# A two-layer graph network on one core: the edges ordered by source in four passes, not three, and the set-up in a new order

## The chip, the cores and the metric

The kernel runs on one core of a Trainium2 chip. The metric is the device time of one execution in microseconds (us), the median of several runs. The engines are TensorE (PE, with its weight load PEld), VectorE (DVE), ScalarE (ACT), GpSimd (POOL) and SyncE (SP), which here only issues transfers and hands on semaphores.

## The reference, cut to what matters

There are 12500 nodes with 128 features and 212500 directed edges, sorted by their target; each has a source and one of nine types. Both layers are a normalisation, a sum over edges and a dense part:

```python
h = jnp.maximum(_layernorm(x, axis=-1), 0.0)
# layer 0
msg = h[src] @ W_msg.T + b_msg + edge_embed[edge_type]
x = x + gru_cell(segment_sum(msg, dst, 12500), h, W_ih, W_hh, b_ih, b_hh)
h = jnp.maximum(_layernorm(x, axis=-1), 0.0)
# layer 1 (edge_index = (src, dst): rows of dst are summed by src)
agg = segment_sum(h[dst], src, 12500)
h = ((1 + eps) * h + agg) @ W1.T + b1
x = x + relu(batchnorm(h)) @ W2.T + b2
```

## The kernel before, in words

Edges stand in 1664 **tiles** of 128, nodes in 98 **blocks** of 128. Since edges are sorted by target, a **step** is a tile against one block of targets, and 1758 steps cover all. 16 steps are a **chunk**, two chunks a **pair** (55 pairs), four tiles or steps a **group** (416 groups of tiles).

*Set-up* (to about 145 us). Node rows are normalised in 14 turns of 7 blocks (VectorE `norm_stats`, `norm_scale`; ACT L747; TensorE), multiplied with W_msg and written to `msg_table`. From turn DIG_AT on a turn also makes one of 13 pieces of digit one-hots (`digit_fields` L1111 to L1114, `digit_onehots` L982 and L985), from which TensorE counts, for each **pass** (a range of tiles, PASSES), how many of its edges have their source in each block. SP loads the x of turn i + 4 only behind the write of the table of turn i - 1 (L434 to L447). Then the fields of the edges are transposed (L1577, copied by ACT L786), the start of each block in each pass is computed (L1163 to L1188), and tables of keys and source blocks are made (L1189 to L1194). ACT clears Y, the sums (L795 to L798), then banks of PSUM. When VectorE has made the first one-hots it lets SP go (`lastrow_set`, L1258). SP then writes pads into the rows of chunks that no edge will fill (L459), waits for them, and begins its **relays** (L476): one for each group of gathered tiles, which gives the tiles to TensorE (`tiles_in`) and a ring slot back to POOL (`slot_free`). To the relays of the first NPASS x 98 groups two pads at a block's end are tied (L469).

*Layer 0* (to about 2250 us). POOL gathers the message rows of each tile by indirect transfer (L678), four a group, into a ring of eight groups. TensorE sums them by one-hots of the target (L1617), adds the types (L1631, L1639), and VectorE adds the banks into Y (L1246). In the same loop the rank of every edge in the order by source is found (L1233, L1237). Behind it VectorE makes the positions and, in `sum_blocks` (L1264), the table of blocks for the sums of layer 1. The cell and the second normalisation follow (to about 2446 us).

*Layer 1, picks* (to about 4634 us). For each step a one-hot (VectorE L1389) picks the rows of h for the tile's edges (TensorE L1748), ACT moves them into the ring with their key (L889, L891), and POOL scatters them to `rows_by_src` in HBM (L708), each to its place in the order by source. One pass fills one stretch of chunks there. The ring holds eight groups, 32 tiles.

*Layer 1, sums.* As soon as all tiles of a pass have landed (`landed`, L549), its chunks can be loaded (L554, 1088 KB each, two buffers) and summed: key one-hots on VectorE (L1397), TensorE (L1763), an addition into Y (L1407). `pick_phases` plans this by hand: for each pass but the last the pair at which its sums start and how many chunks a pair takes (SUM_RATE). Picks and sums then stand in one order on every engine, group by group (`picks_and_sums` on PE L1733 and DVE L1409, `feed` on SP L562). Before, the plan has no sums up to pair 32, four a pair in pairs 32 to 46 and three in 47 (63 chunks of pass 0), then six a pair in 48 to 53 and three in 54 (39 chunks of pass 1). The 23 chunks of the last pass are summed behind the last scatter, in a stage of their own (`layer1_sum`, L1787), then the dense part and the output follow.

## Time and profile before

| | |
|---|---|
| time before, median of 3 runs | 4821.97 us (4818.87 to 4826.31) |
| the profiled execution's own time | 4818.48 us |
| its span in the profile | 4816.1 us |
| busy: PE, PEld | 3113.9 us (65%), 2574.1 us (53%) |
| busy: DVE, ACT | 2705.4 us (56%), 1585.2 us (33%) |
| busy: POOL | 3378.7 us (70%) |
| scatters L708, gathers L678 | 1664 each, 1654.8 and 1584.9 us busy |

Busy time says which engine does much; the chain of work that ended last says which one set the end. A group of instructions has its busy time, the mean of one, and the idle time of the engine just before it with what ended that ("issue" is time in which the profile shows nothing waited for). In a timeline a row is start, duration, engine, line, operation, and in brackets the idle time ahead of it with its releaser.

### The profile page before, as it was taken

How to read it: one execution, taken by the hardware profiler on the slowest of the kernel's cores; microseconds unless marked ns; L12 is line 12 of the kernel's file. 1: busy time of each engine (PE TensorE's matmuls, PEld its weight loads, DVE VectorE, ACT ScalarE, POOL GpSimd, SP SyncE). 2: the span in 40 equal slices, each digit the busy share in tenths (PEclk: the TensorE clock that was granted, in tenths of full speed). 3: DMA queues.
4: the chain of work that ended last, by engine and by line, in shares of the span. 5: the costliest groups of instructions: out<-in, count | busy, mean ns of one | idle time of the engine just before them, and what ended most of it. 6: DMA issues, size and time to landing. Idle time of an engine off the chain costs nothing.

```text
span 4816.1 us, 81761 instructions
## 1 busy us (share of the span) xinstructions
PE 3113.9 (65%) x17495; PEld 2574.1 (53%) x17496; DVE 2705.4 (56%) x4814; ACT 1585.2 (33%) x3268; POOL 3378.7 (70%) x3536
## 2 busy tenths in 40 slices
PE   4577777777777777767944444444446777777767
PEld 3455555555555555555733333333336676767756
DVE  7787777777777777765741111111104655656657
ACT  4433333333333333333442222222222222222246
POOL 1577777777777777775257777777777777777763
PEclk9665555655555555556965555555557888888989
DMA  5332333333333222111222222222224555555565
GB/s 153 97 83 80 80 81 80 80 81 81 81 81 80 69 53 53 52 53 48 79 87 81 85 82 81 81 81 86 81 81 168 190 189 190 190 200 201 198 211 166
DMA packets 316378, 514.30 MB, mean 107 GB/s; under 512 B 73398, under 2 KB 231785, under 8 KB 300237
## 3 DMA queue, kind: packets, MB, share of 16 engines
q1 hardware_dynamic: 209293, 286.59, 18.3%
q0 software_dynamic: 106944, 226.05, 15.8%
q8 instruction: 62, 1.02, 0.1%
q14 instruction: 79, 0.65, 0.0%
HBM read 331.72 MB, written 180.64 MB: 106 GB/s over the span
## 4 chain that ended last, share of the span: by engine, by line
POOL 61%; issue 24%; PE 5%; DVE 3%; DMA 3%; ACT 1%; POOLq 1%; SPq 1%; DVEq 0%; ACTq 0%
POOL sb_ring L678 31%; POOL rows_by_src L708 30%; PE ps L1787 2%; PE ps L1763 1%; DMA sb_stepE<-rows_by_src 1%; PE ps L1748 1%; DMA rows_by_src<-sb_cf 1%; DVE sb_Y L1407 1%; DMA rows_by_src<-sb_ring,sb_idxslot 1%; PE ps L1807 0%; PE ps L1799 0%; POOL sb_oh L693 0%; PE ps L1760 0%; DVE sb_stepE L982 0%; SPq L466 0%
## 5 line engine op out<-in xcount | busy, mean ns | idle before, releaser
L708 POOL DMA_INDIRECT rows_by_src<-sb_ring,sb_idxslot x1664 | 1654.8, 994 | 549.8 <-issue 501.6
L678 POOL DMA_INDIRECT sb_ring<-msg_table,sb_idxslot x1664 | 1584.9, 952 | 513.9 <-issue 503.9
L1748 PE MATMUL ps<-sb_H,sb_oh 128*128 x3520 | 742.6, 379 | 852.2 <-ACT ps L883 696.8
L1748 PEld LDWEIGHTS ps<-sb_H,sb_oh 128*128 128x128 f32 x3520 | 644.9, 275 | 946.3 <-issue 945.9
L1617 PE MATMUL ps<-sb_ring,sb_oh 128*128 x3520 | 875.1, 422 | 379.3 <-SPq L480 306.1
L1617 PEld LDWEIGHTS ps<-sb_ring,sb_oh 128*128 128x128 f32 x3520 | 747.4, 309 | 467.8 <-issue 456.0
L1389 DVE TENSOR_SCALAR sb_oh<-sb_oh,sb_cf 128x512 f32<-128x512 bf16 x440 | 220.6, 503 | 1028.2 <-PE ps L1748 1028.2
L807 ACT CAST sb_counts<-ps 54x512 bf16<-54x512 f32 x440 | 254.8, 579 | 1303.5 <-PE ps L1631 1297.5
L889 ACT CAST sb_ring<-sb_skeyE 128x4 f32 (+1 forms) x416 | 82.1, 197 | 1429.7 <-DMA rows_by_src<-sb_ring,sb_idxslot 1422.0
L1246 DVE TENSOR_TENSOR sb_Y<-sb_Y,ps 128x512 f32 x440 | 301.4, 685 | 329.8 <-PE ps L1639 324.5
L1631 PE MATMUL ps<-sb_oh,sb_toh 128*54 128x128 bf16 x1760 | 309.5, 295 | 213.3 <-issue 198.6
L1407 DVE TENSOR_TENSOR sb_Y<-sb_Y,ps 128x512 f32 x408 | 278.8, 683 | 170.0 <-PE ps L1763 152.2
L1233 DVE TENSOR_TENSOR sb_ranked<-ps,sb_blk1h 128x396 f32<-128x396 f32 x416 | 236.6, 569 | 208.8 <-PE ps L316 196.6
L1631 PEld LDWEIGHTS ps<-sb_oh,sb_toh 128*54 128x54 bf16 x1760 | 170.3, 135 | 342.5 <-issue 300.0
L1214 DVE TENSOR_REDUCE sb_blks<-sb_blk1h 128x99 bf16<-128x396 bf16 x417 | 339.4, 814 | 0.0
L891 ACT COPY sb_ring<-ps 128x512 f32<-128x512 f32 x416 | 241.3, 580 | 194.5 <-PE ps L1748 194.5
L1763 PEld LDWEIGHTS ps<-sb_stepE 128*128 128x128 f32 x1632 | 266.1, 234 | 3.0
L1763 PE MATMUL ps<-sb_stepE 128*128 128x128 f32 x1632 | 267.0, 318 | 0.0
L802 ACT CAST ps<-sb_zeros_b 54x512 f32<-54x512 bf16 x442 | 257.3, 582 | 14.0
L814 ACT CAST ps<-sb_zeros_b 128x512 f32<-128x512 bf16 x438 | 252.9, 577 | 12.6 <-DVE sb_Y L1246 12.6
L1639 PE MATMUL ps<-sb_emb_b,sb_counts 54*128 54x128 bf16 x1760 | 250.7, 290 | 4.3 <-ACT sb_counts L807 4.3
L1397 DVE TENSOR_TENSOR sb_stepE<-sb_stepE,sb_cf 128x512 f32<-128x512 f32 x204 | 137.6, 692 | 203.0 <-PE ps L1763 116.8
(237 smaller groups left out, 4032.0 us busy)
## 6 DMA issues: line engine op xcount, KB each, us to landing
sb_stepE<-rows_by_src SPq DMA_DIRECT2D x114, 1088.0 KB
sb_oh<-step_targets SPq DMA_DIRECT2D x110, 512.0 KB
rows_by_src<-sb_cf SPq DMA_DIRECT2D x588, 68.0 KB
sb_ring<-msg_table,sb_idxslot POOLq DMA_INDIRECT x1664
rows_by_src<-sb_ring,sb_idxslot POOLq DMA_INDIRECT x1664
sb_ring<-rows_by_src SPq DMA_DIRECT2D x11, 1088.0 KB, 5.1
msg_table<-sb_oh SPq DMA_DIRECT2D x14, 448.0 KB, 3.2
sb_oh<-in_x SPq DMA_DIRECT2D x49, 128.0 KB, 2.1
```

The source lines that it names most:

```text
L678: pool.indirect_dma_start(out=ring[:, r * G + q, 0:F], out_offset=None, in_=table_d[:, :], in_offset=bass.IndirectOffsetOnAxis(ap=idxslot[ ...
L708: pool.indirect_dma_start(out=rows_d[:, :], out_offset=bass.IndirectOffsetOnAxis(ap=idxslot[:, h, g * G + q:g * G + q + 1], axis=0), in_=r ...
L802: return nc.scalar.copy(bank(5 + k)[0:TROWS, :], zeros_b[0:TROWS, :])
L807: nc.scalar.copy(counts[:, k, :], bank(5 + k)[0:TROWS, :]).then_inc(S("counts_moved"), 1)
L814: nc.scalar.copy(bank(1 + (g + 2) % G), zeros_b[:, :]).then_inc(S("agg_zero"), 1)
L1214: vs.tensor_reduce(blks[:, slot, :], own_blocks(slot).rearrange("p q b -> p b q"), axis=AX.X, op=ALU.add) \
L1246: vs.tensor_tensor(yb, yb, bank(1 + g), ALU.add).then_inc(S("agg_added"), 1)
L1407: vs.tensor_tensor(yb, yb, bank(GPC + g), ALU.add).then_inc(S("bank_free"), 1)
L1617: mm(o, oh[:, k, s, :], ringf[:, ds(tile, F)], start=False, stop=True, skip_group_check=True)
L1631: m = mm(o, type_cols(k, s, q * HALVES // G), ohb[:, k, s, 1:2 * P:2], start=False, stop=True, skip_group_check=True)
L1748: m = mm(picked_ps[:, ds(slot, P)], pick[g][:, q * P:(q + 1) * P], H[:, ds(off, P)], start=False, stop=True, skip_group_check=True)
L1763: m = mm(o, srows[h][:, g * G + q, 0:F], skeys[g][:, q * P:(q + 1) * P], start=q == 0, stop=True, skip_group_check=True)
```

## The change

Passes are 384, 640, 384 and 256 tiles where they were 896, 512 and 256. The chunks of the passes are 31, 47, 31 and 23 (132) where they were 63, 39 and 23 (125). The plan of picks and sums becomes: four chunks a pair in pairs 25 to 31 and three in 32; none in 33 to 35; four in 36 to 46 and three in 47; four in 48 to 52, six in 53, five in 54. SUM_RATE may now hold several rates for a pass. The tables over NPASS grow by a pass. `sum_blocks` works in two cuts, as its buffer would not hold 17 columns of steps at once. In the set-up the digit pieces start at turn 6, the tables of keys and source blocks are made before the starts of blocks, and ACT clears Y behind the banks. In front of the last stage two waits are added, and starts of passes 2 and 3 stand in another bank.

```diff
@@ -61,7 +61,7 @@
 DPIECE = P
 DPIECES = COLS // DPIECE
 DROWS, DW = DCOLS * NHI, DCOLS * NLO
-DIG_AT = 3
+DIG_AT = 6
 NG = 2
 GW = NG * P
 TURNS = BLOCKS // NG
@@ -73,8 +73,8 @@
 WTURNS = -(-NPAD // WIDE)
 WSLOTS = 4
 FINW = NPAD // FIN
-PASSES = (896, 512, 256)
-SUM_RATE = (4, 6)
+PASSES = (384, 640, 384, 256)
+SUM_RATE = (((PAIRS, 4),), ((PAIRS, 4),), ((5, 4), (2, 6)))
 NPASS = len(PASSES)
 PADS = EPAD - E
 USED = [n + BLOCKS for n in PASSES[:-1]] + [(PASSES[-1] * P - PADS) // P + BLOCKS]
@@ -99,16 +99,19 @@
     plan, at = [(0, 1, None, 0, 0), (1, turns, None, 0, 0), (turns, turns + 1, None, 0, 0)], turns + 1
     for z in range(NPASS - 1):
         a = -(-(-(-(TILES_BY[z] + BLOCKS) // CH)) // 2)
-        assert at <= a
         plan.append((at, a, None, 0, 0))
-        s, n, rate = FIRST_C[z], SCHUNKS[z], SUM_RATE[z]
-        plan.append((a, a + 1, s, rate, rate))
-        full = n // rate
-        plan.append((a + 1, a + full, s + rate, rate, rate))
-        at = a + full
-        if n % rate:
-            plan.append((at, at + 1, s + full * rate, n % rate, rate))
-            at += 1
+        at, s, end = max(a, at), FIRST_C[z], FIRST_C[z + 1]
+        for pairs, rate in SUM_RATE[z]:
+            full = min(pairs, (end - s) // rate)
+            lone = int(s == FIRST_C[z])
+            if lone:
+                plan.append((at, at + 1, s, rate, rate))
+            plan.append((at + lone, at + full, s + lone * rate, rate, rate))
+            at, s = at + full, s + full * rate
+            if full < pairs and s < end:
+                plan.append((at, at + 1, s, end - s, rate))
+                at, s = at + 1, end
+        assert s == end
     assert at <= PAIRS
     plan.append((at, PAIRS, None, 0, 0))
     return [p for p in plan if p[1] > p[0]]
@@ -792,11 +795,6 @@
                                zeros_b[:, :].unsqueeze(1).to_broadcast([P, m // 512, 512]))
                 return nc.scalar.copy(Y[:, a + m:b], zeros_b[:, 0:b - a - m])
 
-            zero_y(3 * SW, Y.shape[1])
-            act.wait_ge(S("fields_read"), 1)
-            act.wait_ge(S("loc_out"), 16)
-            zero_y(0, 3 * SW).then_inc(S("y_zero"), 1)
-
 
             def zero_counts(k):
                 return nc.scalar.copy(bank(5 + k)[0:TROWS, :], zeros_b[0:TROWS, :])
@@ -818,6 +816,12 @@
                 zero_counts(k).then_inc(S("counts_zero"), 1)
             for g in range(G):
                 nc.scalar.copy(bank(1 + g), zeros_b[:, :]).then_inc(S("agg_zero"), 1)
+
+            zero_y(3 * SW, Y.shape[1])
+            act.wait_ge(S("fields_read"), 1)
+            act.wait_ge(S("loc_out"), 16)
+            zero_y(0, 3 * SW).then_inc(S("y_zero"), 1)
+
             for g in range(GPC):
                 move_counts(g, g % 2)
                 if g >= 2:
@@ -1157,13 +1161,19 @@
             vs.tensor_copy(lastf[:, 3:4], LOC[:, 0:1]).then_inc(S("field"), 1)
             vs.tensor_copy(fld[1].bitcast(bf16)[:, 0:SW], LOC).then_inc(S("loc_ready"), 1)
 
+            tmp = fldi[2][:, 0:TILES]
+            vs.memset(sblkE[:, TILES:TILES + G], 0.0)
+            link(vs.tensor_scalar(tmp, srcI, 7, None, ALU.logical_shift_right))
+            link(vs.tensor_copy(sblkE[:, 0:TILES], tmp))
+            link(vs.tensor_scalar(tmp, srcI, P - 1, None, ALU.bitwise_and))
+            link(vs.tensor_copy(skeyE[:, :], tmp))
 
             dve.wait_ge(S("starts_ps_s"), 1)
             dve.wait_ge(S("fields_moved"), 8)
-            early = NPASS - 1
-            starts, firsts = fldi[1][:, 896:896 + NPASS * NBK], fld[1][:, 1200:1200 + NPASS * NBK]
+            early = 2
+            starts, firsts = fldi[1][:, 896:896 + NPASS * NBK], fld[1][:, 1300:1300 + NPASS * NBK]
             vs.tensor_copy(starts[:, 0:early * NBK], bank(7)[:, 256:256 + early * NBK])
-            link(vs.tensor_copy(starts[:, early * NBK:], bank(3)[:, 256:256 + NBK]))
+            link(vs.tensor_copy(starts[:, early * NBK:], bank(3)[:, 256:256 + (NPASS - early) * NBK]))
             link(vs.tensor_scalar(starts, starts, 7, None, ALU.logical_shift_right))
             firsts3 = firsts.rearrange("p (z b) -> p z b", b=NBK)
             link(vs.tensor_tensor(firsts3, starts.rearrange("p (z b) -> p z b", b=NBK),
@@ -1186,12 +1196,6 @@
             link(vs.tensor_scalar(low, lastv, CH - 1, None, ALU.bitwise_and))
             link(vs.tensor_scalar(lastv, lastv, 4, 11, ALU.logical_shift_right, ALU.logical_shift_left))
             link(vs.tensor_tensor(lastv, lastv, low, ALU.bitwise_or))
-            tmp = fldi[2][:, 0:TILES]
-            vs.memset(sblkE[:, TILES:TILES + G], 0.0)
-            link(vs.tensor_scalar(tmp, srcI, 7, None, ALU.logical_shift_right))
-            link(vs.tensor_copy(sblkE[:, 0:TILES], tmp))
-            link(vs.tensor_scalar(tmp, srcI, P - 1, None, ALU.bitwise_and))
-            link(vs.tensor_copy(skeyE[:, :], tmp))
             nc.vector.sem_inc(S("fields_read"), 1)
 
 
@@ -1263,13 +1267,16 @@
                     layer0(j, k)
             def sum_blocks():
 
-                tmp = digits.bitcast(bf16)[:, 0:SS * (BLOCKS - 1)].rearrange("p (s b) -> p s b", s=SS)
+                cuts = (0, SS // 2, SS)
                 vs.tensor_scalar(step_at, const("step"), float(P), None, ALU.mult)
                 link(vs.tensor_copy(bstep_s, const("done")))
                 for z in range(NPASS):
-                    link(vs.tensor_tensor(tmp, step_at.unsqueeze(2).to_broadcast([P, SS, BLOCKS - 1]),
-                                          base_s[:, z, 1:BLOCKS].unsqueeze(1).to_broadcast([P, SS, BLOCKS - 1]), ALU.is_ge))
-                    link(vs.tensor_reduce(part_s, tmp, axis=AX.X, op=ALU.add))
+                    for a, b in zip(cuts, cuts[1:]):
+                        tmp = digits.bitcast(bf16)[:, 0:(b - a) * (BLOCKS - 1)].rearrange("p (s b) -> p s b", s=b - a)
+                        link(vs.tensor_tensor(tmp, step_at[:, a:b].unsqueeze(2).to_broadcast([P, b - a, BLOCKS - 1]),
+                                              base_s[:, z, 1:BLOCKS].unsqueeze(1).to_broadcast([P, b - a, BLOCKS - 1]),
+                                              ALU.is_ge))
+                        link(vs.tensor_reduce(part_s[:, a:b], tmp, axis=AX.X, op=ALU.add))
                     link(vs.tensor_tensor(bstep_s, bstep_s, part_s, ALU.add))
                 vs.tensor_scalar(boff_s, bstep_s, float(P), None, ALU.mult).then_inc(S("src_tables"), 1)
 
@@ -1463,6 +1470,7 @@
                     add_b2(j - 1, r)
 
             dve.wait_ge(S("picked"), GROUPS)
+            dve.wait_ge(S("sum_done"), (OV + 2) * GPC)
             nc.vector.sem_inc(S("bank_free"), 2 * GPC)
             for piece in range(V_PIECES):
                 key_onehots(0, 0, 0, piece)
@@ -1566,7 +1574,7 @@
                 if f == 1:
                     pe.wait_ge(S("src_counted"), 1)
                     for z in range(NPASS):
-                        o = bank(7)[:, 256 + z * NBK:256 + (z + 1) * NBK] if z < NPASS - 1 else bank(3)[:, 256:256 + NBK]
+                        o = bank(7 if z < 2 else 3)[:, 256 + z % 2 * NBK:256 + (z % 2 + 1) * NBK]
                         m = mm(o, digits[0:DROWS, D_COL + z:D_COL + z + 1].to_broadcast([DROWS, P]),
                                const("before")[0:DROWS, 0:NBK], start=True, stop=True)
                     m.then_inc(S("starts_ps_s"), 1)
@@ -1788,6 +1796,7 @@
                     m.then_inc(S("sum_done"), 1)
 
             pe.wait_ge(S("bank_clear"), TGROUPS + GPC)
+            pe.wait_ge(S("bank_free"), OV * GPC)
             nc.tensor.sem_inc(S("sum_done"), 2 * GPC)
             sum_loop(pe, layer1_sum)
```

## Rows read from the trace of the kernel before

**Rows 1.** The page: span; chain that ended last, by engine and by line.
```profile
span 4816.1 us, 81761 instructions
...
POOL 61%; issue 24%; PE 5%; DVE 3%; DMA 3%; ACT 1%; POOLq 1%; SPq 1%; DVEq 0%; ACTq 0%
```

**Rows 2.** Groups by line, POOL, 1000 to 1400 us: count, busy, mean ns, idle before.
```profile
L678 POOL DMA_INDIRECT sb_ring<-msg_table,sb_idxslot x321 | 303.0, 944 | 97.5 <-issue 97.5
```

**Rows 3.** The same view of 1800 to 2100 us.
```profile
L678 POOL DMA_INDIRECT sb_ring<-msg_table,sb_idxslot x241 | 227.4, 944 | 73.2 <-issue 73.2
```

**Rows 4.** The same view of 2700 to 3000 us.
```profile
L708 POOL DMA_INDIRECT rows_by_src<-sb_ring,sb_idxslot x236 | 228.2, 967 | 71.7 <-issue 71.7
```

**Rows 5.** The same view of 3800 to 4200 us.
```profile
L708 POOL DMA_INDIRECT rows_by_src<-sb_ring,sb_idxslot x302 | 308.4, 1021 | 91.7 <-issue 90.8 <-ACT sb_ring L891 0.9
```

**Rows 6.** The same view of 4480 to 4650 us.
```profile
L708 POOL DMA_INDIRECT rows_by_src<-sb_ring,sb_idxslot x105 | 108.4, 1032 | 46.8 <-issue 30.7 <-ACT sb_ring L891 16.2
```

**Rows 7.** Windows of L1389, three stretches: length, busy (count), granted clock, DMA share.
```profile
2694.00:3465.00 771.00, 79.61 (x160) 0.51 0.24 82
3722.50:4242.90 520.40, 53.21 (x104) 0.87 0.54 190
4280.00:4583.40 303.40, 25.00 (x48) 0.90 0.59 207
```

**Rows 8.** Waits of ACT, 3722 to 4242 us: total, times, longest.
```profile
ACT sb_ring L889 <- DMA rows_by_src<-sb_ring,sb_idxslot: 392.6, 95, 8.6
```

**Rows 9.** Waits of ACT, 4280 to 4583 us.
```profile
ACT sb_ring L891 <- PE ps L1748: 158.6, 33, 9.9
```

**Rows 10.** Timeline of DVE, 4290 to 4300 us.
```profile
4297.51 0.69 DVE L1397 TENSOR_TENSOR sb_stepE<-sb_stepE,sb_cf 128x512 f32<-128x512 f32 x1 [4.43 <-DMA sb_stepE<-rows_by_src]
```

**Rows 11.** Timeline of POOL, 4290 to 4300 us.
```profile
4297.73 1.30 POOL L708 DMA_INDIRECT rows_by_src<-sb_ring,sb_idxslot  x1 [0.30 <-issue]
```

**Rows 12.** Groups by line, POOL, 3600 to 3700 us.
```profile
L708 POOL DMA_INDIRECT rows_by_src<-sb_ring,sb_idxslot x77 | 77.3, 1004 | 23.3 <-issue 22.7 <-ACT sb_ring L891 0.6
```

**Rows 13.** Timeline of DVE, 50 to 180 us: start, us, line, operation, [idle before <-releaser].
```profile
64.75 1.03 DVE L1111 TENSOR_SCALAR sb_Y<-sb_Y 128x1664 int32<-128x1664 int32 x1 [12.31 <-DMA sb_Y<-packed_edges]
...
71.94 0.20 DVE L973 RECIPROCAL sb_smalls<-sb_smalls 128x7 f32<-128x7 f32 x1
...
74.43 1.86 DVE L982 TENSOR_TENSOR sb_stepE<-sb_Y,sb_iota_b 128x1664 bf16<-128x1664 bf16 x1
...
130.70 1.89 DVE L982 TENSOR_TENSOR sb_stepE<-sb_Y,sb_iota_b 128x1664 bf16<-128x1664 bf16 x1 [2.99 <-PE ps L1544]
...
155.87 0.36 DVE L1165 CAST sb_Y<-ps 128x198 int32<-128x198 f32 x1 [3.85 <-ACT sb_stepE L786]
...
163.19 1.03 DVE L1191 TENSOR_SCALAR sb_Y<-sb_stepE 128x1664 int32<-128x1664 int32 x1
```

**Rows 14.** Timeline of ACT, 160 to 180 us: clearing of Y.
```profile
163.53 6.18 ACT L791 CAST sb_Y<-sb_zeros_b 128x7168 f32<-128x7168 bf16 x1
```

**Rows 15.** Timeline of DVE, 185 to 190 us: first addition into Y.
```profile
189.01 0.69 DVE L1246 TENSOR_TENSOR sb_Y<-sb_Y,ps 128x512 f32 x1 [9.53 <-PE ps L1639]
```

**Rows 16.** Timeline of SP, 170 to 190 us: pads of unused rows.
```profile
171.99 6.68 SPq L459 DMA_DIRECT2D rows_by_src<-sb_cf  x4
```

**Rows 17.** Chain that ended last, 170 to 200 us, in order of time.
```profile
177.29 8.72 DMA rows_by_src<-sb_cf
```

**Rows 18.** Timeline of POOL, 190 to 200 us: the 33rd gather.
```profile
199.24 0.94 POOL L678 DMA_INDIRECT sb_ring<-msg_table,sb_idxslot  x1 [8.00 <-SPq L484]
```

**Rows 19.** Timeline of DVE, 2216 to 2250 us: sum_blocks, then the last additions.
```profile
2217.18 1.77 DVE L1270 TENSOR_TENSOR sb_ranked<-sb_smalls,sb_base_s 128x1552 bf16<-128x1552 f32 x1
...
2221.01 1.77 DVE L1270 TENSOR_TENSOR sb_ranked<-sb_smalls,sb_base_s 128x1552 bf16<-128x1552 f32 x1
...
2239.05 0.69 DVE L1246 TENSOR_TENSOR sb_Y<-sb_Y,ps 128x512 f32 x1 [3.28 <-PE ps L1639]
```

**Rows 20.** Timeline of POOL, end of the scatters.
```profile
4633.02 0.97 POOL L708 DMA_INDIRECT rows_by_src<-sb_ring,sb_idxslot  x1 [0.30 <-issue]
```

## The prediction, made before the changed kernel was run

> **What bounds the kernel now.** I read the chain that ended last first: 61% of the span is GpSimd (POOL) and 24% is "issue", which here is the gap between two of its indirect transfers; every other engine has 5% or less [rows 1]. The reader is to see two long runs of 1664 transfers each, gathers (L678) and then scatters (L708), with a short cell stage between them and a last stage of 182 us behind them. So the second view is POOL's groups by line, in stretches. A gather takes 0.944 us plus 0.30 of issue, 321 in 400 us, and it does so with pads being written and without them [rows 2, 3]. A scatter comes every 300/236 = 1.271 us while no sums run beside it [rows 4] and every 400/302 = 1.325 us beside four sums a pair [rows 5]. In neither stretch does POOL wait for anybody to speak of (0.9 us). At the end it does: 16.2 us for ACT's filling of a ring slot [rows 6]. That wait is what the change can take away; nearly all else on POOL's path stays.
>
> Why it waits is in the third view, the pick one-hots of VectorE (L1389, eight a pair). Twenty pairs without sums take 771/20 = 38.6 us, thirteen with four sums 520.4/13 = 40.0 us, both the pace of POOL (a pair holds 32 x 1664/1758 = 30.3 tiles, and 30.3 x 1.271 = 38.5, x 1.325 = 40.1). Six pairs with six sums take 303.4/6 = 50.6 us [rows 7]. So at four sums POOL is the bound and ACT waits for scatters to land, 392.6 us of 520 [rows 8]; at six the picks are, and ACT waits for TensorE instead, 158.6 us [rows 9]. The 10.5 us by which each of the six pairs is late eat the lead of the picks, up to 32 tiles in the ring, first, and only the rest reaches POOL as the 16.2 us.
>
> **The change part by part.** The own time of the profiled execution is 4818.48 us (span 4816.1 and 2.4 around it). The median of the runs, 4821.97, lies 3.5 above it.
>
> *Sums in the last pairs.* Before, pairs 48 to 54 carry 39 sums: six pairs of six and one of three. After, the second piece ends earlier and these pairs carry 4 x 5, 6 and 5 = 31. Pairs 48 to 52 then go at POOL's 40 us and only 53 and 54 at some 50. Their lateness, about 10.5 us and, with five sums, 8, is 19 us; the start of the third piece at pair 48 may add some 10. With a lead of 32 tiles or 32 x 1.325 = 42 us, POOL need not wait: -16.2 us. Bounds: -17 (all waits, with a part of the 0.9) and -8 if half of them stay.
>
> *Sums in all.* Passes of 384, 640, 384 and 256 tiles need 31 + 47 + 31 + 23 = 132 chunks where 63 + 39 + 23 = 125 were. The last part stays at 23, so the last stage is unchanged, and 109 sums go beside scatters where 102 did. A sum costs POOL (1.325 - 1.271) x 30.3 / 4 = 0.41 us [rows 4, 5], so seven cost +2.8 us (0 to +5). They lie beside picks in pairs 25 to 32, which ran without. These pairs hold 31 sums at four a pair, so they keep POOL's pace as rows 7 has it for four.
>
> What a sum does to a scatter is to be seen in one place: a scatter begun beside two additions and one-hots of VectorE takes 1.30 us, not 0.97 [rows 10, 11]. The Trainium skill (SBUF — State Buffer, "Who interferes with whom") has it that a tensor_tensor with both inputs in SBUF, as L1397, contends with GpSimd's reads and not with its writes, and infers that descriptor generation needs the write side; an addition with one input in PSUM, as L1407, would not contend at all. By that rule the seven sums would cost nothing and the sum below would be 2.8 us lower. The trace speaks for the cost, which the sum keeps.
>
> *Starts of pieces.* There are three (pairs 25, 36, 48) where there were two. A start takes VectorE's lead of one chunk over TensorE, some 20 us, not POOL's time: POOL waited 0.6 us over the start at pair 32 [rows 12]. For pass 1, SP waits (L551) until tile 1024 has landed. At pair 36 the picks are at tile 1152 x 1664/1758 - 2 = 1088, 64 ahead. The picks lead the scatters by some 40 tiles (the ring's 32 and two groups in PSUM), so tile 1024 was issued some 24 tiles or 30 us earlier. I take +0.5 (0 to +4).
>
> *The set-up, digits.* VectorE idles 12.31 us until the packed edges are back [rows 13]. With DIG_AT 6 three norm turns (71.94 to 74.43, 2.5 us each) go in there, but the digit fields then begin behind them. The third of them needs a load of x that SP issues only behind the table write of its turn before. I estimate the fields at 70 rather than 64.75, so 7.5 - 5.3 = 2 us are won, and 1 more because less of TensorE's work ends behind the digits (2.99 us of waiting at 130.70 [rows 13]): -3 (0 to -5) for the start of the gathers and for all that follows on VectorE.
>
> *The set-up, block and key tables.* The four operations from 163.19 on, 4.3 us with their memset, are moved to where VectorE idles 3.85 us for ACT [rows 13], so -3.85. The fourth pass adds a step of every loop over NPASS: two more one-partition pairs and a third more in the rest, +1.5. So VectorE lets SP go (lastrow_set) 5.5 us earlier (2 to 8). ACT's clearing of Y goes behind the clearing of banks. It is 12,800 columns, some 11 us at the 6.18 us of its first 7168 [rows 14]. It is covered: begun at some 164 as before it ends by 176, and the first addition into Y comes at 189 [rows 15]. Without that cover it would cost the 11.
>
> *Pads.* What SP is then let go for grows: five transfers for unused rows, not four. The four take 6.68 us to issue and the last lands at 186.0, 14.0 us after the first was issued [rows 16, 17], for 46 rows of each partition; with 60 the same rate gives 18.3 us, +4.3 (bounds: +1.7 for one more issue alone, +5). Queued behind them on SP are the relays that hand tiles to TensorE and slots back to POOL. POOL stands 8.00 us before the 33rd gather until SP gives the first slot, at 199.24 [rows 18]. So the earlier start of gathers is worth nothing by itself (the wait is 3 us longer); what counts is SP's path, -5.5 + 4.3 = -1.2 us (-6 to +3). The 98 further pairs of pads run in the relays of groups 294 to 391. They cost nothing while a relay with its pads is shorter than POOL's four gathers, and the rate with and without pads is the same, 0.80 and 0.80 a us [rows 2, 3].
>
> *Tables of sums.* `sum_blocks` takes 3.84 us a pass, three times [rows 19]; at 17 columns in two cuts four take some 16.3, +4.8 us of VectorE between additions of layer 0. Behind it VectorE waits 3.28 us for TensorE [rows 19], so there is cover; the rest is caught up against POOL, whose last gather is at 2244. I take +1 (0 to +5).
>
> *The end.* The last stage begins when the last scatter, issued at 4633.02 [rows 20], has landed. It stays 182 us, and both added waits (sum_done and bank_free, in front of the last stage) ask for what is done by then: 0.
>
> Sum: -16.2 + 2.8 + 0.5 - 1.2 + 1 = -13.1, so 4805.4 us for the profiled execution; with the 3.5 of the median, **4809 us**.
>
> **The rivals.** *A, forecast:* 4804 to 4812.
>
> *B, more is won.* The fifth transfer costs only its issue (1.7) so that SP's path is 4 us shorter, and the seven sums, in pairs with air on every engine, cost nothing: -16.2 - 4 + 0.5 + 1 = -18.7, **4803**; down to 4797. For it: in pairs 25 to 32 no other engine is near its bound. Against it: the last of the four lands 8.7 us after its issue [rows 17], which looks like transfer, not issue.
>
> *C, no change.* The ring's lead is not full when pair 53 begins, since the start at pair 48 has taken from it, and half of the 16.2 us stays; or the lead is spent elsewhere. Then -8 + 2.8 + 1 + 1 + 0 = -3, **4819** (4812.5 to 4831). For it: the third piece still starts at pair 48, with six pairs behind it in which to recover. It is also the outcome if the change does not do what it says: the plan still puts six and five sums in the last two pairs.
>
> *D, slower.* The lead is gone at pair 53. Pair 54 now has five sums, not three, and they are worked off at 50.6/6 = 8.4 us each [rows 7]. If fewer than 10 tiles of lead are left at pair 53, the two more sums lie behind the last scatter, in front of the last stage: +16.8 in place of the gain, +2.8 + 1 - 1.2, together +19, **4841**. It decides from pairs 48 to 52 taking over 46 us each. Against it: at four sums a pair ACT has waited for scatters in three quarters of the time [rows 8], so TensorE catches up.
>
> **How the numbers follow.** A 0.42, B 0.19, C 0.32, D 0.07. About 0.2% or 9.6 us can be told from no change: below 4812.3 is faster (A nearly all, B), above 4831.6 slower. Faster 0.60, within 0.33, slower 0.07. The range goes from 4799, within B, to 4825, well into C.
>
> **What would show it.** Right: no POOL wait for ACT at L708 over 2 us in the last 200 us; pairs 48 to 52 at 40 us; POOL's 33rd gather at about 198; 0.41 us a sum from pair 25 on, where a pair takes 40 and not 38.5 us; the last scatter about 13 us earlier and 182 us behind it. Wrong: a wait of SP for landed tiles at pair 36 that reaches POOL; gathers slower than 1.247 us between 1700 and 2100 us, where pads are new; the 33rd gather later than 199; sums of pair 54 behind the last scatter.

## The result and the profile after

The changed kernel takes 4811.67 us, median of 16 runs (4806.76 to 4814.41), beside 4822.75 us for the kernel before on the same chip (16 runs, 4818.87 to 4828.70): ratio 0.9974, interval 0.9967 to 0.9982, or 11 us less. The profiled execution took 4806.39 us, 12.1 less than the one before had; its span is 4804.3 us [before: rows 1]. In the code the lines have moved: L708 is now L711, L678 is L681, L1389 is L1396, L891 is L895.

The page: span; chain by engine; the two groups of transfers (busy, mean ns, idle before them).

```profile
span 4804.3 us, 83981 instructions
...
POOL 65%; issue 24%; PE 3%; DMA 2%; DVE 2%; ACT 1%; POOLq 1%; SPq 1%; ACTq 0%; DVEq 0%
...
L711 POOL DMA_INDIRECT rows_by_src<-sb_ring,sb_idxslot x1664 | 1658.1, 996 | 534.8 <-issue 501.1
L681 POOL DMA_INDIRECT sb_ring<-msg_table,sb_idxslot x1664 | 1584.0, 952 | 519.8 <-issue 503.6
```

The kernel is bound as before, by POOL and the gaps between its transfers. POOL holds four points more of the chain: before, the chain of 4280 to 4640 us ran back through sums and picks (18% of it was L708), and now it stays on the scatters (67% is L711). Groups by line of POOL, 4400 to 4640 us, the place of [rows 6]:

```profile
L711 POOL DMA_INDIRECT rows_by_src<-sb_ring,sb_idxslot x168 | 171.7, 1022 | 51.2 <-issue 50.0 <-ACT sb_ring L895 1.2
```

Where 16.2 us were waited for ACT, 1.2 are left, and no single wait at a scatter in the whole stage is above 0.3 us (the waits of POOL, 2500 to 4640 us):

```profile
POOL rows_by_src L711 <- issue: 490.8, 1615, 0.3
...
POOL rows_by_src L711 <- ACT sb_ring L895: 4.0, 13, 0.3
```

The same view of 1800 to 2100 us and 2700 to 3000 us [rows 3, 4] and of 3850 to 4250 us [rows 5] has no new price: a gather 944 ns, a scatter 968 without sums and 1016 beside them.

```profile
L681 POOL DMA_INDIRECT sb_ring<-msg_table,sb_idxslot x240 | 226.5, 944 | 72.9 <-issue 72.9
...
L711 POOL DMA_INDIRECT rows_by_src<-sb_ring,sb_idxslot x236 | 228.5, 968 | 71.7 <-issue 71.7
...
L711 POOL DMA_INDIRECT rows_by_src<-sb_ring,sb_idxslot x303 | 307.9, 1016 | 92.0 <-issue 91.1 <-ACT sb_ring L895 0.9
```

Timeline of POOL: the first gather, the 33rd with the wait ahead of it in brackets [rows 18], and the last scatter [rows 20].

```profile
138.37 1.51 POOL L681 DMA_INDIRECT sb_ring<-msg_table,sb_idxslot  x1 [0.78 <-POOL sb_idxslot L671]
...
200.09 0.94 POOL L681 DMA_INDIRECT sb_ring<-msg_table,sb_idxslot  x1 [13.96 <-SPq L487]
...
4621.45 0.97 POOL L711 DMA_INDIRECT rows_by_src<-sb_ring,sb_idxslot  x1 [0.30 <-issue]
```

I read each kernel by four events on POOL: the 33rd gather, the last gather, the first and the last scatter (starts, us). "Scatters" is the difference of the last two. The labels below "after" are the experiments of the next section.

```
kernel           33rd gather  last gather  first scatter  last scatter  scatters   span
before             199.24       2243.96      2453.79        4633.02     2179.2    4816.1
after              200.09       2244.06      2453.52        4621.45     2167.9    4804.3
setup_only         192.62       2235.96      2445.33        4626.03     2180.7    4810.1
passes_only        206.48       2250.12      2460.16        4627.98     2167.8    4811.5
late_pads          (no wait)    2230.69      2440.22        4609.67     2169.5    4793.5
late_dig3          (no wait)    2233.72      2442.79        4614.09     2171.3    4796.9
four_sixes         200.59       2244.66      2457.70        4628.71     2171.0    4811.7
mid_sixes          202.62       2246.59      2456.57        4650.33     2193.8    4833.0
no_key_onehots     200.25       2244.33      2454.28        4583.07     2128.8    4765.7
no_sum_adds        201.52       2249.24      2459.27        4640.31     2181.0    4823.9
scalar_keys          -          2230.76      2441.39        4582.52     2141.1    4765.2
scalar_keys_f32      -          2232.60      2442.64        4585.27     2142.6    4767.8
```

The whole gain lies in the scatters, 11.3 us. Up to the first of them the two kernels are 0.3 us apart, and 182.9 us of the span lie behind the start of the last (183.1 before). That hides two things of some size which cancel in the set-up. Timeline of VectorE [rows 13]: the digit fields behind the norm turns, the first one-hots, and the step behind the digits, which before began at 134.78.

```profile
69.85 1.00 DVE L1115 TENSOR_SCALAR sb_Y<-sb_Y 128x1664 int32<-128x1664 int32 x1
...
74.06 1.89 DVE L986 TENSOR_TENSOR sb_stepE<-sb_Y,sb_iota_b 128x1664 bf16<-128x1664 bf16 x1
...
130.73 0.42 DVE L1133 TENSOR_TENSOR sb_ranked<-ps,sb_cf 104x256 f32<-104x256 f32 x1 [1.69 <-PE ps L1552]
```

The digits and all behind them come 4.1 us sooner, SP is let go for the pads at 166.25 and not at 171.99, and yet the 33rd gather is 0.85 us later. Timeline of SP [rows 16] and the chain of 160 to 205 us in order of time [rows 17], in which each SPq row is one issue and the last row is the last transfer, from its issue to its landing:

```profile
166.25 12.13 SPq L462 DMA_DIRECT2D rows_by_src<-sb_cf  x5
```

```profile
166.25 0.38 SPq L462
166.67 1.55 SPq L462
168.26 4.09 SPq L462
172.39 4.56 SPq L462
176.99 10.24 DMA rows_by_src<-sb_cf
```

The same chain in the kernel before, ahead of [rows 17]:

```profile
171.99 0.38 SPq L459
172.41 1.29 SPq L459
173.75 3.50 SPq L459
```

Five transfers take SP 12.13 us to issue where four took 6.68, and the last lands at 187.2, 21.0 us after the first was begun, where it was 14.0. Of the 7.0 us more, 5.5 are issue: the third and the fourth take 4.09 and 4.56 us, where before the third took 3.50. The last one of all takes 1.4 in both.

### The profile page after: what moved, and what is told of

The parts are those of the page before. It is cut to its first block, busy times and chain, and to the rows that moved or that the text cites. A ratio compares the mean times of both kernels' runs of the same rounds, so it can differ in the third digit from the quotient of the medians.

```text
span 4804.3 us, 83981 instructions
## 1 busy us (share of the span) xinstructions
PE 3129.6 (65%) x17753; PEld 2592.4 (54%) x17754; DVE 2749.1 (57%) x4884; ACT 1581.7 (33%) x3268; POOL 3379.6 (70%) x3536
## 4 chain that ended last, share of the span: by engine, by line
POOL 65%; issue 24%; PE 3%; DMA 2%; DVE 2%; ACT 1%; POOLq 1%; SPq 1%; ACTq 0%; DVEq 0%
POOL rows_by_src L711 33%; POOL sb_ring L681 31%; PE ps L1795 2%; DMA rows_by_src<-sb_ring,sb_idxslot 1%; DMA rows_by_src<-sb_cf 1%; PE ps L1816 0%; PE ps L1808 0%; POOL sb_oh L696 0%; DVE sb_stepE L986 0%; DVE sb_smalls L965 0%; POOLq L164 0%; DVE sb_stepE L989 0%; SPq L469 0%; SPq L462 0%; POOLq L160 0%
## 5 line engine op out<-in xcount | busy, mean ns | idle before, releaser
L711 POOL DMA_INDIRECT rows_by_src<-sb_ring,sb_idxslot x1664 | 1658.1, 996 | 534.8 <-issue 501.1
L681 POOL DMA_INDIRECT sb_ring<-msg_table,sb_idxslot x1664 | 1584.0, 952 | 519.8 <-issue 503.6
L1756 PE MATMUL ps<-sb_H,sb_oh 128*128 x3520 | 720.8, 371 | 798.9 <-ACT ps L887 641.4
L1756 PEld LDWEIGHTS ps<-sb_H,sb_oh 128*128 128x128 f32 x3520 | 627.1, 268 | 888.1 <-issue 887.6
L1396 DVE TENSOR_SCALAR sb_oh<-sb_oh,sb_cf 128x512 f32<-128x512 bf16 x440 | 220.8, 503 | 881.3 <-PE ps L1756 881.3
L1250 DVE TENSOR_TENSOR sb_Y<-sb_Y,ps 128x512 f32 x440 | 301.5, 685 | 328.3 <-PE ps L1647 320.9
L1414 DVE TENSOR_TENSOR sb_Y<-sb_Y,ps 128x512 f32 x436 | 298.2, 684 | 263.1 <-PE ps L1771 254.4
L1771 PEld LDWEIGHTS ps<-sb_stepE 128*128 128x128 f32 x1744 | 284.7, 234 | 3.0
L1771 PE MATMUL ps<-sb_stepE 128*128 128x128 f32 x1744 | 286.1, 318 | 0.0
L812 ACT CAST ps<-sb_zeros_b 128x512 f32<-128x512 bf16 x438 | 252.9, 577 | 18.9 <-DVE sb_Y L1250 18.9
L887 ACT CAST ps<-sb_zeros_b 128x512 f32<-128x512 bf16 x420 | 247.2, 589 | 13.2
```

The source lines that it names most:

```text
L681: pool.indirect_dma_start(out=ring[:, r * G + q, 0:F], out_offset=None, in_=table_d[:, :], in_offset=bass.IndirectOffsetOnAxis(ap=idxslot[ ...
L711: pool.indirect_dma_start(out=rows_d[:, :], out_offset=bass.IndirectOffsetOnAxis(ap=idxslot[:, h, g * G + q:g * G + q + 1], axis=0), in_=r ...
L812: nc.scalar.copy(bank(1 + (g + 2) % G), zeros_b[:, :]).then_inc(S("agg_zero"), 1)
L1250: vs.tensor_tensor(yb, yb, bank(1 + g), ALU.add).then_inc(S("agg_added"), 1)
L1414: vs.tensor_tensor(yb, yb, bank(GPC + g), ALU.add).then_inc(S("bank_free"), 1)
L1756: m = mm(picked_ps[:, ds(slot, P)], pick[g][:, q * P:(q + 1) * P], H[:, ds(off, P)], start=False, stop=True, skip_group_check=True)
```

## The experiments

The edits are to the kernel after; those of 4, 9 and 10 are to the version of 3.

**1. The set-up's half alone (setup_only).**

```diff
-PASSES = (384, 640, 384, 256)
-SUM_RATE = (((PAIRS, 4),), ((PAIRS, 4),), ((5, 4), (2, 6)))
+PASSES = (896, 512, 256)
+SUM_RATE = (((PAIRS, 4),), ((PAIRS, 6),))
```

> The new order of the set-up alone, with the old three passes and the old plan of sums (four a pair, then six). The theory (the two halves of the change add up, and the set-up's own gain was swallowed by the fifth transfer of pads): the one-hots are ready 5 us earlier, four transfers land 14 us behind the first issue as before, so the 33rd gather is issued at 194 us (199.2 before, 200.1 in the changed kernel) and the span is 5 us shorter than before (ratio 0.9990). Rival (the transfers of pads run against POOL's own first gathers, which also start earlier, so that SP's path is not shortened): 33rd gather at 198 to 200, ratio 1.000. POOL's waits for ACT at the end stay 16 us in both.

Measured: 4813.48 us, ratio 0.9980 (0.9971 to 0.9990), a little more than was expected. The 33rd gather is 6.6 us earlier than before, with 5.72 us of waiting ahead of it; SP issues its four pads from 165.46 in 6.88 us. Of these, 8.5 us are still there at the first scatter, 7.0 at the last, 6.0 in the span. Waits of POOL, 4350 to 4630 us:

```profile
POOL rows_by_src L711 <- ACT sb_ring L895: 10.6, 5, 3.9
```

So waits at the end come with the old parts of 896, 512 and 256 and six sums a pair, though 10.6 us here and not the 16 expected.

**2. The parts alone (passes_only).** The set-up in the old order; Y is cleared ahead of the banks again, and the block and key tables stand behind the ranks, as before:

```diff
-DIG_AT = 6
+DIG_AT = 3
...
+            zero_y(3 * SW, Y.shape[1])
+            act.wait_ge(S("fields_read"), 1)
+            act.wait_ge(S("loc_out"), 16)
+            zero_y(0, 3 * SW).then_inc(S("y_zero"), 1)
...
-            vs.memset(sblkE[:, TILES:TILES + G], 0.0)
```

> The four passes and the new plan of sums alone, with the old order of the set-up. Theory: the waits of POOL at the end fall from 16 us to under 2, seven sums more cost 3 us; in the set-up the fifth transfer of pads and the fourth pass in VectorE's loops are now paid without the new order: 33rd gather at 206 us. Together -16 + 3 + 7 = -6 us, ratio 0.9988. Rival (the gain came from the order of the set-up and not from the plan): ratio 1.000 or above.

Measured: 4818.53 us, ratio 0.9991 (0.9981 to 1.0). The scatters take 2167.8 us, as in the kernel after, and POOL has no wait at the end; but the 33rd gather comes at 206.48, 7.2 us later than before, behind a wait of 17.27. The pads begin at 173.02 and the first pad of a block goes out at 194.69. The parts give 11.4 us in the scatters and take 6.4 in front of them; the set-up's new order gives 6.6 back. By the span the halves are worth 6.0 and 4.6 us, 10.6 together, where the whole is worth 11.8.

**3. The pads behind the relays (late_pads).** The transfers for unused rows are no longer in front of the first relay, but in the last groups of layer 0:

```diff
-            fixed = 0
-            for z in range(NPASS):
-                for c in range(USED[z] // CH, SCHUNKS[z]):
...
-            wait(sp, "pads_out", fixed)
...
+            unused = [(z, c) for z in range(NPASS) for c in range(USED[z] // CH, SCHUNKS[z])]
...
+                if r < len(unused):
+                    z, c = unused[r]
+                    q = max(0, USED[z] - c * CH)
+                    sp.wait_ge(S("pads_out"), padded * 32 + r * 16)
+                    sp.dma_start(rows_d.rearrange("(c p k) w -> c p k w", p=P, k=CH)[FIRST_C[z] + c][:, q:CH, :],
+                                 const("pad").unsqueeze(1).to_broadcast([P, CH - q, RW])).then_inc(S("pads_out"), 16)
```

> The changed kernel with the five transfers of pads for unused rows taken from in front of SP's first relay and issued one at a time in the relays of groups 392 to 396, behind all pads of blocks. Theory (SP's pads in front of the relays are what sets the 33rd gather, 200.1 us after 13.96 us of POOL waiting): relays begin at 166 instead of 187 us, the cover of ACT's clearing of Y (until 175.7) is gone and becomes the next wait, the first slot comes back at 182 to 186, POOL waits 0 to 2 us, and the kernel is 12 to 14 us faster than the changed one: ratio to before 0.9945. Rival (the first tiles would have landed and been summed no earlier, since the gathers and their landing are slow in the beginning, or SP's relays fall behind at groups 392 to 396 and POOL pays there): ratio 0.997.

Measured: 4795.21 us, ratio 0.9944 (0.9927 to 0.9960). Timeline of POOL, its wait for the first returned slot:

```profile
188.02 0.94 POOL L678 DMA_INDIRECT sb_ring<-msg_table,sb_idxslot  x1 [0.30 <-SPq L479]
```

The wait of 13.96 us is gone whole and the last gather is 13.4 us earlier. The five transfers now go out in five relays, spread over 22 us beside running gathers, and cost POOL nothing (no wait above 0.3 us from 2060 to 2240 us). The line of their issue, with the shortest, median and longest duration in ns:

```profile
L502 SPq DMA_DIRECT2D rows_by_src<-sb_cf x5: 372/393/671, 2114.1 to 2135.5; - x5
```

Spread out, none of them takes SP over 0.7 us; one behind the other, two of them took over 4 us each. It is the row of closely following issues that costs, and not the issue of such a transfer.

The chain of this run has the clearing of Y in it (ACT, 164.86 to 175.9), then TensorE's first sums, without a wait of POOL behind them: the cover of the clearing is nearly used up here, but it holds.

**4. The digits back in the old place, with late pads (late_dig3).**

```diff
-DIG_AT = 6
+DIG_AT = 3
```

> The kernel with the late pads, but the digit pieces begin at turn 3 as before and not at turn 6. With the pads out of the way POOL's first gather, and no longer SP's first slot, should be what counts. Theory: the first gather comes 3 to 4 us later (142 instead of 138.7), VectorE's part behind it as well, and the kernel is 3 us slower than with the late pads: last gather near 2234 instead of 2230.7, ratio to before 0.995. Rival (the clearing of Y or the relays still set the first slot): last gather unchanged within 1 us.

Measured: 4799.65 us, ratio 0.9945 (0.9928 to 0.9962), not to be told from late_pads by the ratio. The traces tell more: the first gather starts at 141.31 and not at 138.70, and the last at 2233.72 and not at 2230.69. With SP's wait out of the way the start of the gathers counts one for one, 2.6 us in and 3.0 out.

**5. Four pairs of six sums instead of one (four_sixes).** The piece before last takes six sums in its first four pairs:

```diff
-SUM_RATE = (((PAIRS, 4),), ((PAIRS, 4),), ((5, 4), (2, 6)))
+SUM_RATE = (((PAIRS, 4),), ((PAIRS, 4),), ((4, 6), (PAIRS, 4)))
```

> The changed kernel with six sums a pair in pairs 48 to 51, then four and three, instead of four in 48 to 52, six and five. The same 31 sums and the same passes. Theory (a pair of six is 10 us late, the lead of the picks over the scatters absorbs 42 us, the start at pair 48 takes 10 of them): 10 + 4 x 10.5 = 52, so POOL waits some 10 us for ACT around pairs 51 and 52 and the kernel is 8 to 10 us slower than the changed one, ratio to before 0.9993. Rival (the waits before came from having many sums near the end, where no time is left to recover; with four and three sums at the end they vanish): no wait, ratio 0.997.

Measured: 4812.51 us, ratio 0.9979 (0.9969 to 0.9989). The 10 us of waits that the main theory expected do not come. Pairs 48 to 51 take 51.9, 53.3, 49.8 and 52.2 us from the first pick of one to that of the next, 47 us more than four at POOL's 40, and yet (waits of POOL, 3850 to 4640 us):

```profile
POOL rows_by_src L711 <- ACT sb_ring L895: 1.5, 5, 0.3
```

The lead of the picks is at least 47 us here, then, and not the 42 that the prediction took.

**6. Six sums a pair in the middle (mid_sixes).** The same rate in pass 1, far from the end:

```diff
-SUM_RATE = (((PAIRS, 4),), ((PAIRS, 4),), ((5, 4), (2, 6)))
+SUM_RATE = (((PAIRS, 4),), ((PAIRS, 6),), ((5, 4), (2, 6)))
```

> The changed kernel with six sums a pair instead of four for the second pass (pairs 36 to 42, then five in 43), far from the end. Theory A (a pair of six is 10 to 12 us late and POOL waits once the lateness is over the lead of the picks; the run with four pairs of six was 46 us late without a wait, and before, the first wait came in the fifth pair, so the lead is near 50 us and not the 42 of the ring alone): 7.8 pairs x 11 = 86 us late, so POOL waits for ACT some 30 to 36 us, first in pair 40 or 41, and the kernel is as much slower than the changed one (ratio to before 1.004 to 1.005). Theory B (only sums near the end cost, since the last scatters have nothing behind them to hide in; or TensorE, fed earlier, keeps pace): waits under 5 us, ratio 0.998.

Measured: 4837.68 us, ratio 1.0030 (1.0021 to 1.0040). Waits of POOL, 3850 to 4300 us:

```profile
POOL rows_by_src L711 <- issue: 97.4, 307, 2.4
POOL rows_by_src L711 <- ACT sb_ring L895: 25.6, 14, 7.6
```

The scatters take 25.9 us more than in the kernel after, where 30 to 36 were expected; all but some tenths of the waits of this stretch, 25.0, fall between 4050 and 4190 us. Pair 36 takes 60.9 us (59.4 in the kernel after), pairs 37 to 42 take 50.5, 51.2, 49.6, 50.4, 50.6 and 50.7, pair 43 takes 44.4: 88 us more than eight at 40. Less the 25 that POOL waited, 63 us were covered by the lead. Pairs 44 to 47 then go in 12.8, 18.7, 27.4 and 35.9 us, 65 less than four at 40, and have it back. This is more than the 47 us of experiment 5, and the lead isn't the same everywhere: pair 36 follows three pairs without sums, at the end of which the picks are some 54 tiles ahead of the scatters, and at pair 48 some 45 (8 x 4 x 1664/1758 tiles for each pair begun, less the scatters begun by then). In the kernel before, pairs 48 to 53 take 303.2 us [rows 7, L1389], 63 more than six at 40, and POOL waited 16.2: 47 us were covered there too. Late picks cost wherever there are enough of them in a row; the end of the kernel is no special place.

**7. The key one-hots left out (no_key_onehots).**

```diff
-                vs.tensor_tensor(skeys[g].rearrange("p (q e) -> p q e", e=P),
-                                 srows[k][:, g * G:(g + 1) * G, KEY:KEY + 1].to_broadcast([P, G, P]),
-                                 iota_f.unsqueeze(1).to_broadcast([P, G, P]), ALU.is_equal).then_inc(S("key_oh_v"), 1)
+                nc.vector.sem_inc(S("key_oh_v"), 1)
```

> Leaves out the key one-hots on VectorE of the 109 sums that run beside the picks (two inputs in SBUF, four of 0.69 us a sum); the output of layer 1 is not the reference's. It asks what of a sum stretches POOL's scatters from 0.967 us alone to 1.015 (mean in 3800 to 4400 us of the changed kernel). If it is the one-hots: mean back to 0.97 to 0.98, the scatter stage some 40 us shorter. If it is the additions into Y: mean 1.01, stage as long as before. If it is the loads of 1088 KB a sum on the DMA engines: 1.01 also, and in the next run.

**8. The additions of the sums left out (no_sum_adds).**

```diff
-                vs.tensor_tensor(yb, yb, bank(GPC + g), ALU.add).then_inc(S("bank_free"), 1)
+                nc.vector.sem_inc(S("bank_free"), 1)
```

> Leaves out the additions of the 109 early sums into Y on VectorE (one input in SBUF, one in PSUM, four of 0.69 us a sum); the output of layer 1 is not the reference's. If the additions stretch the scatters: mean of L711 beside four sums back to 0.97 to 0.98. If the one-hots do: 1.01 to 1.02 as in the changed kernel. If both do in part, each of the two runs shows its part.

Measured: 4767.75 us without the one-hots and 4825.91 without the additions, a run each. Both keep every load, every scatter and TensorE's work. Groups by line of POOL, 3850 to 4250 us, first without the one-hots:

```profile
L711 POOL DMA_INDIRECT rows_by_src<-sb_ring,sb_idxslot x313 | 305.2, 975 | 95.0 <-issue 93.9 <-ACT sb_ring L895 1.1
```

then without the additions:

```profile
L711 POOL DMA_INDIRECT rows_by_src<-sb_ring,sb_idxslot x298 | 310.3, 1041 | 90.3 <-issue 89.4 <-ACT sb_ring L895 0.9
```

Beside the 1016 ns of the kernel after: it is the one-hots, and neither the additions nor the loads of the sums, that stretch a scatter. By the scatters column they are worth 39.1 us of the 53 that lie above 1664 x 1.271 = 2115 us.

Single scatters show how. In the kernel after 222 of them begin while a key one-hot runs, and these take 1164 ns on the mean; the others take 970 before the first sum and 972 behind it. 298 begin while an addition into Y runs, and take 968. A scatter that begins in a one-hot with 0.3 to 0.4 us still to run takes 1205 ns (27 of them), with 0.4 to 0.5 us 1288 (45), with 0.5 to 0.6 us 1375 (39): the time that the one-hot has left and some 0.83 us. The pair of [rows 10, 11] fits: 0.47 us left, 1.30 us. So it looks held until the one-hot ends. Those that begin in its first 0.02 us are not held (11, at most 970 ns). The pick one-hots do the same, though they are tensor_scalar with one tensor input (timelines of DVE and POOL, no_key_onehots):

```profile
3855.04 0.48 DVE L1396 TENSOR_SCALAR sb_oh<-sb_oh,sb_cf 128x512 f32<-128x512 bf16 x1
...
3855.15 1.21 POOL L711 DMA_INDIRECT rows_by_src<-sb_ring,sb_idxslot  x1 [0.31 <-issue]
```

In that run the scatters that begin in a pick with 0.3 to 0.4 us left take 1176 ns (23).

Without the additions the mean of 3850 to 4250 us is 25 ns longer. No more scatters begin in a key one-hot there (200 in all, 222 with the additions), but they begin earlier in its course and are held longer (1234 ns for 1164); why they meet so, no run here tells. Such means also move by themselves: the kernel of experiment 3, with the same sums, has 1029 ns in the same 400 us where the kernel after has 1016.

**9 and 10. The one-hots as short instructions with one tensor input (scalar_keys, scalar_keys_f32).** To late_pads, four tensor_scalar of 128x128, the key as the scalar operand, in place of one tensor_tensor of 128x512; the iota in bf16, or in float32 as it is:

```diff
-                vs.tensor_tensor(skeys[g].rearrange("p (q e) -> p q e", e=P),
-                                 srows[k][:, g * G:(g + 1) * G, KEY:KEY + 1].to_broadcast([P, G, P]),
-                                 iota_f.unsqueeze(1).to_broadcast([P, G, P]), ALU.is_equal).then_inc(S("key_oh_v"), 1)
+                for q in range(G):
+                    o = vs.tensor_scalar(skeys[g][:, q * P:(q + 1) * P], iota_w[:, :],
+                                         srows[k][:, g * G + q, KEY:KEY + 1], None, ALU.is_equal)
+                o.then_inc(S("key_oh_v"), 1)
```

> The kernel with the late pads, and the key one-hots of the early sums made another way: for each group four tensor_scalar of 128 columns with the key as a scalar of the partition and an iota of bf16 (one input in SBUF), in place of one tensor_tensor of 512 columns with keys and an iota of f32 (two inputs in SBUF). Theory (what stretches the scatters is the second input of the one-hots in SBUF): the mean of L708 beside four sums falls from 1.016 to under 0.98 us, the scatter stage from 2168 to 2130, the whole by some 38 us more than with late pads: ratio to before 0.9865. Rival (it is the one-hots' f32 writes or their share of VectorE's time, whatever the form; or sixteen instructions a sum make VectorE late so that POOL waits for ACT): mean stays over 1.01, ratio 0.994 or above.

> As the run before, but with the iota of f32 that the kernel has. If the number of inputs in SBUF is all that counts, the same as with bf16: ratio 0.9865. If a tensor_scalar with f32 in and out holds POOL up as well (a faster mode that takes both ports), the mean of L708 is 1.0 us or more and the ratio 0.993 or above.

Measured: 4770.75 us (4767.26 to 4774.14), ratio 0.9891 (0.9875 to 0.9908), and 4771.56 us, ratio 0.9891 (0.9874 to 0.9907). Groups by line of POOL, 3850 to 4250 us, bf16:

```profile
L709 POOL DMA_INDIRECT rows_by_src<-sb_ring,sb_idxslot x309 | 306.0, 990 | 93.9 <-issue 92.2 <-ACT sb_ring L893 1.7
```

and float32:

```profile
L708 POOL DMA_INDIRECT rows_by_src<-sb_ring,sb_idxslot x309 | 306.5, 992 | 93.9 <-issue 91.8 <-ACT sb_ring L892 2.1
```

VectorE in the same 400 us, first the kernel after, then scalar_keys:

```profile
L1404 DVE TENSOR_TENSOR sb_stepE<-sb_stepE,sb_cf 128x512 f32<-128x512 f32 x80 | 53.8, 693 | 64.3 <-PE ps L1771 49.3 <-issue 14.8
```

```profile
L1404 DVE TENSOR_SCALAR sb_stepE<-sb_iota_w,sb_stepE 128x128 f32<-128x128 bf16 x320 | 70.0, 302 | 51.9 <-PE ps L1771 36.5 <-issue 15.4
```

VectorE works longer at them (70.0 us for 53.8 in these two groups), and POOL less: the scatters take 28.4 us less than in late_pads, where leaving the one-hots out takes 40.7 less. That is neither of the two expected outcomes: the mean is not under 0.98 us and not over 1.01. The rest, 12 us or some 15 ns a scatter beside sums, stays; the type of the iota doesn't matter. The rest, too, is scatters that begin in a key one-hot: 276 of them, at 1017 ns, and 977 for the others behind the first sum. So these tensor_scalar hold a scatter as well (61 scatters that begin with 0.2 us of one left take 1031 ns, again the time left and 0.83 us), and what changed is that each is over in some 300 ns, with the iota in float32 too, so that a scatter has less to wait for. By this reading it is the length of one instruction that pays, and not the number of its tensor inputs, as a pick of 0.48 us with one tensor input holds a scatter like a key one-hot does. The two were changed together: no run has short tensor_tensor one-hots, so that the length alone does it is not shown. It is the fastest version of this study, 1.1% ahead of the kernel before.

## Why the prediction was right, and where it was not

It forecast 4809 us (4805.4 for the profiled execution), and 4811.67 and 4806.39 came, in the case it held likeliest, near its upper edge of 4812. By its steps:

- *Waits at the end, -16.2.* Right: 16.2 became 1.2, experiment 1 keeps 10.6 with the old parts and experiment 2 has none with the new. The argument for it had a size too small: the lead covers some 47 us at pair 48 and 63 at pair 36 (experiments 5 and 6), not the ring's 32 tiles or 42 us. The picks lead by what is in PSUM as well, as the prediction itself says in the step on starts, where it counts 40 tiles: 40 x 1.325 = 53 us. Here it took the smaller number. Nothing hung on it, as the lateness of the last pairs is 48.1 + 48.7 - 80 = 17 us (pairs 48 and 53).
- *Seven sums, +2.8.* The number fits, but it isn't shown. The page's busy time of the scatters rose from 1654.8 to 1658.1 us, 3.3; and 15.0 us of waits gone against 11.3 us won leaves 3.7, where the prediction had 2.8 for the sums and 0.5 for the starts. But setup_only, with the old 102 sums, has 1660.7 us of busy scatters, more than the kernel after with 109, and five other kernels with these 109 have 1658.2 to 1662.0 (passes_only 1658.8, late_pads 1659.5): how the scatters fall on the one-hots moves it as much as seven sums. That a sum costs is shown by experiment 7, 39.1 / 109 = 0.36 us each. Which work of VectorE causes it was left between the trace and a rule, and the runs answer in two parts. The Trainium skill (SBUF — State Buffer, "Who interferes with whom") says that an addition with one input in PSUM doesn't contend with GpSimd, and the trace agrees: a scatter begun beside an addition takes 968 ns, and without the additions the scatters are no shorter, 1041 ns. It infers that a tensor_tensor with both inputs in SBUF leaves descriptor generation alone, and there the measurement decides otherwise: without the key one-hots a scatter takes 975 ns, not 1016. The scatter reads its indices from SBUF too (sb_idxslot), and whether it is held there or at its descriptors, no run separates.
- *Starts, +0.5.* No wait above 0.3 us anywhere in the scatters, so at the lower end.
- *Digits, -3, and tables, -5.5 for SP's release.* The fields were put at 70 and came at 69.85. VectorE came out of the digits 4.1 us sooner and SP was let go 5.7 us sooner (166.25 for 171.99). Right in the sum: the digits gave 1 us more than put down, and what follows them 0.7 less than its 2.35.
- *Fifth pad transfer, +4.3 (1.7 to 5).* **This is the step that failed.** It cost 7.0 us (21.0 for 14.0), outside its own bound. The rate was taken over from the rows of the four, 14.0 us for 46 rows; the fifth takes 7.0 for 14 rows. Its issue costs SP 5.5 us (12.13 - 6.68), not 1.7: where the kernel before has one long issue (3.50 us), this one has two (4.09 and 4.56). Experiment 3 issues the same five apart from each other, at 0.4 to 0.7 us, so the price is that of following closely. That SP stands at a full queue then is how I read it; no run shows the queue. So SP's path was +0.85 instead of -1.2, and a sign of being wrong that the prediction names, the 33rd gather later than 199, came true (200.09). Experiments 1 and 2 show the two parts apart (-6.6, and +7.2, of which 1.0 is the fourth pass in VectorE's loops), and 3 shows what stood there in all, 13.4 us.
- *Clearing of Y, 0.* Right: its columns are 12,928 and not 12,800, it ran 164.47 to 175.7, and TensorE's first sums waited 19.90 us for SP, not for it. In experiment 3 it comes onto the chain, and POOL still doesn't wait.
- *sum_blocks, +1.* 0. It takes 4 x 4.42 = 17.7 us, with 3.16 us of waiting for TensorE behind it as before [rows 19], and the last gather is at 2244.06 (2243.96 before).
- *The end, 0.* Right, 182.9 for 183.1.

Rival B (4803) had the fifth transfer at 1.7 us, the opposite of what came. C (4819) needed half of the waits to stay; 1.2 of 16.2 us did, as the last pairs' lateness is far within the lead. D (4841) had its threshold at pairs 48 to 52 taking over 46 us each; they take 48.1, 38.3, 40.6, 40.1 and 39.7, and even four in a row of some 50 each did no harm (experiment 5). That picks late beyond the lead cost is real: experiment 6 has it, 0.3% slower than the kernel before, with the waits in the middle.

The sum came out 1.0 us from the profiled execution, which is partly luck. Up to the first scatter it had -1.2 + 1 = -0.2 and -0.3 came, though the fifth transfer cost 2.7 us more than its term: 0.2 came back by an earlier release of SP, 1 by sum_blocks that cost nothing, and 1.1 by which the kernel is quicker between the 33rd gather and the first scatter, which nobody forecast and no row here explains. The scatters missed by 1.6 us (-11.3 for -12.9).

## What to carry to other kernels

Where one engine paces a stage, look at what waits *in front of* the loop as carefully as at the loop: five transfers that nobody needs for 2000 us stood on the critical path for 13.4 us, which is more than the change brought, and moving them costs nothing. Don't extrapolate an issue time by count or rows: a transfer that took 0.4 us to issue by itself took over 4 in a close row of them. And when a transfer of the pacing engine is 5% slower beside another engine's work, leave that work out operation by operation, then sort single transfers by what ran when they began: the costly and the harmless operation took the same time of VectorE here (160 of each in 400 us, at 0.69 us). Cutting the costly one into shorter instructions, though they take longer together, made the kernel 0.5% faster (4795.21 to 4770.75).

## What the runs showed of the hardware

- GpSimd's indirect scatter took 968 ns on the mean with VectorE at picks alone, 1016 beside tensor_tensor with two SBUF inputs (1029 in another kernel with the same sums), 975 without these, 990 and 992 with the same work as shorter tensor_scalar, whether its input was bf16 or float32.
- A scatter begun inside a one-hot of VectorE took the time that the one-hot had left and some 0.83 us (1205, 1288 and 1375 ns at 0.3, 0.4 and 0.5 us left or up to 0.1 more), for tensor_tensor from SBUF and for tensor_scalar alike. One begun inside an addition with one input in PSUM took 968 ns.
- Pad transfers of SP, one behind the other: four were issued in 6.68 us, five in 12.13, of which two took 4.09 and 4.56. Issued some 2 to 7 us apart beside running gathers, each took 0.37 to 0.67 us.
